# Slot rows of a routed MoE layer gathered by a token list, in place of rows scattered into slots

### What is the reference?

```python
x = x + attn(cond(x, mask, ...))            # two attention blocks, x is 32 x 64 x 256, float32
# mixture of experts: T = 2048 tokens, H = 256, E = 8 experts, K = 2, M = 128, 2 shared experts
topk_w, topk_idx = jax.lax.top_k(scores, K)
gp = _leaky(jnp.einsum('th,ehm->etm', x, w_gate))
up = jnp.einsum('th,ehm->etm', x, w_up)
y_all = jnp.einsum('etm,emh->eth', gp * up, w_down)
y_sel = y_all[topk_idx, jnp.arange(T)[:, None], :]
y = (y_sel * topk_w[..., None]).sum(1).reshape(b, s, h)
y = y + _leaky(hidden_states @ sw_gate) * (hidden_states @ sw_up) @ sw_down
x = x + relu(y @ W1 + b1) @ W2 + b2
```

### Which lines change?

The zero fill and the scatters go. SyncE stores x1 in token order in DRAM, in four parts. VectorE builds for each (token, choice) two one-hot rows: of its place within the slot (128 wide) and of its slot (40 wide), the second multiplied by the token number. TensorE sums the 32 products of the two (40 columns each) into one 128 x 40 table, VectorE copies it to integers, and GpSimd gathers the two slots of each pair by indirect DMA with a column of it, into the same ring. For this the row numbers within the slots are computed earlier on VectorE (`slot_ends`, `slot_rows`), the table's block addresses go, and the slot's experts are computed after the token list. Slots have no zero rows any more: unused rows hold token 0, and nothing reads their result.

```diff
-        tab_row = sb('tab_row', [P, SLOTS], I32)
+        token_at = sb('token_at', [P, SLOTS], U32)
+        iota_p = sb('iota_p', [P, P])
+        first_row = sb('first_row', [P, SLOTS])
+        token_id = sb('token_id', [P, NT])
...
-            zero_v = xdram.ap().rearrange('(c q p) d -> c p q d', c=ZPARTS, p=P)
-            with e.Fori(0, ZPARTS) as x:
+            with e.Fori(0, E) as x:
                 e.wait_ge(sems['unit'], due(x + NS))
                 load_unit(gate_e, up_e, down_e, bass.ds(x, 1))
-                e.dma_start(zero_v[bass.ds(x, 1), :, :, :].rearrange('c p q d -> p (c q) d'), zrow[:, :].rearrange('p (o d) -> p o d', o=1).to_broadcast([P, ROWS // P // ZPARTS, D])).then_inc(sems['st_zero'], 16)
-            with e.Fori(ZPARTS, E) as x:
-                e.wait_ge(sems['unit'], due(x + NS))
-                load_unit(gate_e, up_e, down_e, bass.ds(x, 1))
+            x1_v = xdram.ap().rearrange('(t p) d -> p t d', p=P)
+            for g in range(G):
+                e.wait_ge(sems['x1'], due(TG * (g + 1)))
+                e.dma_start(x1_v[:, g * TG:(g + 1) * TG, :], xs[:, g * TG:(g + 1) * TG, :]).then_inc(sems['st_x1'], 16)
             out_v = out.rearrange('(t two) s d -> (two s) t d', two=2)
-
-            def load_slots(s):
-                if s >= XQ:
-                    e.wait_ge(sems['bx_t'], due(s - XQ + 1))
-                for t in range(2):
-                    row_j = e.value_load(tab_row[0:1, 2 * s + t:2 * s + t + 1], min_val=0, max_val=ROWS - P)
-                    e.dma_start(xq[:, s % XQ, t, :], xdram.ap()[bass.ds(row_j, P), :]).then_inc(sems[f'ld_xq{s % XQ}'], 16)
 
             def store_slots(s):
                 e.wait_ge(sems['by'], due(s + 1))
                 e.dma_start(ydram.ap()[2 * s * P:2 * (s + 1) * P, :].rearrange('(t p) d -> p t d', p=P), yb[:, s % 2, :, :]).then_inc(sems[f'st_y{s % 2}'], 16)
-            e.wait_ge(sems['tab'], 2)
-            e.wait_ge(sems['st_x'], 16 * 2 * NT)
-            for s in range(XQ):
-                load_slots(s)
             e.wait_ge(sems['unit'], due(U))
+            e.wait_ge(sems['inv'], 1)
             for c in range(KD):
                 e.dma_start(fstage[:, c, :], kp('f_W1')[:, c, :]).then_inc(sems['ld_f'], 16)
-            for s in range(PAIRS2 + 2):
-                if s + XQ < PAIRS2:
-                    load_slots(s + XQ)
-                if s >= 2:
-                    store_slots(s - 2)
-                if s == 9:
+            for s in range(PAIRS2):
+                store_slots(s)
+                if s == 7:
                     for c in range(2):
                         e.wait_ge(sems['f_l'], due(c + 1))
                         e.dma_start(fstage[:, c, :].rearrange('p (k n) -> p k n', n=D), kp('f_W2')[:, c * 4:c * 4 + 4, :]).then_inc(sems['ld_f'], 16)
...
-            e.wait_ge(sems['st_zero'], 16 * ZPARTS)
-            for b, (t0, n) in enumerate(BATCHES):
-                e.wait_ge(sems['pos'], due(b + 1))
-                for t in range(t0, t0 + n):
-                    for r in range(2):
-                        e.indirect_dma_start(out=xdram.ap()[:, :], out_offset=bass.IndirectOffsetOnAxis(ap=posi[:, t, r:r + 1], axis=0), in_=xs[:, t, :], in_offset=None).then_inc(sems['st_x'], 16)
+            e.iota(iota_p[:, :], pattern=[[1, P]], base=0, channel_multiplier=0, allow_small_or_imprecise_dtypes=True)
+            e.iota(first_row[:, :], pattern=[[P, SLOTS]], base=0, channel_multiplier=0, allow_small_or_imprecise_dtypes=True)
+            e.iota(token_id[:, :], pattern=[[P, NT]], base=0, channel_multiplier=1, allow_small_or_imprecise_dtypes=True).then_inc(sems['p_inv'], 1)
             split_unit(U - 1)
+
+            def gather_x(s):
+                if s >= XQ:
+                    e.wait_ge(sems['bx_t'], due(s - XQ + 1))
+                    e.wait_ge(sems[f'ld_xq{s % XQ}'], 32 * (s // XQ))
+                for t in range(2):
+                    e.indirect_dma_start(out=xq[:, s % XQ, t, :], out_offset=None, in_=xdram.ap()[:, :], in_offset=bass.IndirectOffsetOnAxis(ap=token_at[:, 2 * s + t:2 * s + t + 1], axis=0)).then_inc(sems[f'ld_xq{s % XQ}'], 16)
+            e.wait_ge(sems['inv'], 1)
+            e.wait_ge(sems['st_x1'], 16 * G)
+            for s in range(PAIRS2):
+                gather_x(s)
+
...
-                e.tensor_copy(posi[:, ts, :], posf[:, ts, :]).then_inc(sems['pos'], 1)
+                rlink(e.tensor_copy(posi[:, ts, :], posf[:, ts, :]))
...
+            def places_one_hot(b):
+                t0, n = BATCHES[b]
+                ts = slice(t0, t0 + n)
+                rlink(e.tensor_scalar(topi[:, ts, 0:2], posi[:, ts, :], P - 1, None, ALU.bitwise_and))
+                rlink(e.tensor_copy(topf[:, ts, 2:4], topi[:, ts, 0:2]))
+                if b == 0:
+                    e.wait_ge(sems['p_inv'], 1)
+                e.tensor_tensor(place_of[:, ts, :, :], iota_p[:, :].rearrange('p (a b q) -> p a b q', a=1, b=1).to_broadcast([P, n, 2, P]), topf[:, ts, 2:4].rearrange('p t (r o) -> p t r o', o=1).to_broadcast([P, n, 2, P]), ALU.is_equal).then_inc(sems['one_hot'], 1)
+
+            def slots_one_hot(b):
+                t0, n = BATCHES[b]
+                ts = slice(t0, t0 + n)
+                if b == 0:
+                    rlink(e.tensor_tensor(topf[:, :, 4:6], posf[:, :, :], topf[:, :, 2:4], ALU.subtract))
+                rlink(e.tensor_tensor(slot_of[:, ts, :, :], first_row[:, :].rearrange('p (a b j) -> p a b j', a=1, b=1).to_broadcast([P, n, 2, SLOTS]), topf[:, ts, 4:6].rearrange('p t (r o) -> p t r o', o=1).to_broadcast([P, n, 2, SLOTS]), ALU.is_equal))
+                flat = 'p t r j -> p t (r j)'
+                e.tensor_tensor(slot_of[:, ts, :, :].rearrange(flat), slot_of[:, ts, :, :].rearrange(flat).bitcast(F32), token_id[:, ts].rearrange('p (t o) -> p t o', o=1).to_broadcast([P, n, 2 * SLOTS]), ALU.mult).then_inc(sems['one_hot'], 1)
+
+            def slot_ends():
                 e.wait_ge(sems['rank_t'], NB)
                 counts = batch_bank(NB - 1)[:, BANK - E:BANK].rearrange('p (e o) -> p e o', o=1)
 
                 rlink(e.scalar_tensor_tensor(nt_gt[:, :, :], iota_j[:, 0:16].rearrange('p (o k) -> p o k', o=1).to_broadcast([P, E, 16]), float(P), counts.to_broadcast([P, E, 16]), ALU.mult, ALU.is_lt))
                 rlink(e.reduce_sum(nt[:, :], nt_gt[:, :, :], AX_X))
                 rlink(e.tensor_tensor_scan(ends[:, :], rmask[0][:, 0, 1:1 + E], nt[:, :], 0.0, ALU.mult, ALU.add))
+                rlink(e.tensor_tensor(shift[:, :], ends[:, :], nt[:, :], ALU.subtract))
+                rlink(e.scalar_tensor_tensor(shift[:, :], iota_e[:, :], -float(CAP // P), shift[:, :], ALU.mult, ALU.add))
+
+            def slot_rows():
+                rlink(e.scalar_tensor_tensor(rk[:, :, :], shift[:, :].rearrange('p (e o) -> p e o', o=1).to_broadcast([P, E, NT]), float(P), rk[:, :, :], ALU.mult, ALU.add))
+                rlink(e.tensor_tensor(rprod[:, :, :, :], oh[:, :, :, :], rk[:, :, :].rearrange('p e (t o) -> p t o e', o=1).to_broadcast([P, NT, 2, E]), ALU.mult))
+                rlink(e.reduce_sum(posf[:, :, :], rprod[:, :, :, :], AX_X))
+
+            def token_list():
+                e.wait_ge(sems['inv_t'], 1)
+                e.tensor_copy(token_at[:, :], bank[1][:, 0:SLOTS]).then_inc(sems['inv'], 1)
+
+            def slot_experts():
                 rlink(e.tensor_tensor(ended[:, :, :], iota_j[0:1, :].rearrange('p (j o) -> p j o', o=1).to_broadcast([1, SLOTS, E]), ends[0:1, :].rearrange('p (o e) -> p o e', o=1).to_broadcast([1, SLOTS, E]), ALU.is_ge))
                 rlink(e.reduce_sum(slot_e[:, :], ended[:, :, :], AX_X))
                 rlink(e.scalar_tensor_tensor(slot_d[:, :], slot_e[:, :], float(E - 1), powers[:, :], ALU.min, ALU.mult))
                 rlink(e.reduce_sum(slot_w[:, :], slot_d[:, :].rearrange('p (w n) -> p w n', n=WORD), AX_X))
+                e.tensor_copy(yrow[:, :, :], posf[:, :, :])
                 e.tensor_copy(tab_w[0:1, :], slot_w[:, :]).then_inc(sems['tab'], 1)
-                rlink(e.tensor_tensor(begun[:, :, :], ended[:, :, :], nt[0:1, :].rearrange('p (o e) -> p o e', o=1).to_broadcast([1, SLOTS, E]), ALU.mult))
-                rlink(e.reduce_sum(slot_s[:, :], begun[:, :, :], AX_X))
-                rlink(e.scalar_tensor_tensor(slot_r[:, :], slot_e[:, :], float(CAP // P), slot_s[:, :], ALU.mult, ALU.subtract))
-                rlink(e.tensor_tensor(slot_p[:, :], slot_r[:, :], iota_j[0:1, :], ALU.add))
-                e.tensor_scalar(tab_row[0:1, :], slot_p[:, :], float(P), None, ALU.mult).then_inc(sems['tab'], 1)
-
-            def row_table():
-                rlink(e.tensor_tensor(shift[:, :], ends[:, :], nt[:, :], ALU.subtract))
-                rlink(e.scalar_tensor_tensor(shift[:, :], iota_e[:, :], -float(CAP // P), shift[:, :], ALU.mult, ALU.add))
-                rlink(e.scalar_tensor_tensor(rk[:, :, :], shift[:, :].rearrange('p (e o) -> p e o', o=1).to_broadcast([P, E, NT]), float(P), rk[:, :, :], ALU.mult, ALU.add))
```

(44 more changed lines are left out.)

### What does the profiler show before the change?

The page is one execution under the profiler, slowest core; times in us unless marked ns, Lnnn a source line. Parts: engine busy times, 40 slices in busy tenths (PEclk is TensorE's granted clock), DMA queues, the critical chain, the costliest instruction groups (busy, mean ns, idle before and its releaser), DMA issues.

```text
span 536.0 us, 11845 instructions
## 1 busy us (share of the span) xinstructions
PE 473.7 (88%) x3961; PEld 422.1 (79%) x3961; DVE 373.8 (70%) x943; ACT 259.6 (48%) x542; POOL 270.9 (51%) x245
## 2 busy tenths in 40 slices
PE   3845889989999999999989896799989579999997
PEld 1734779878899988898889785589989359898986
DVE  5865999989999999999875557557674434444522
ACT  3325675536666565565642312347565224454442
POOL 3747868766987878787830677500000533425100
PEclk9966999989999999999997988879999969999999
DMA  8370106519091640010010222255762211212011
GB/s 263 88 190 5 27 1 199 167 45 319 0 299 63 218 144 29 0 29 1 1 31 1 83 105 95 92 190 183 233 194 98 86 38 54 80 41 91 29 40 39
DMA packets 51615, 52.17 MB, mean 97 GB/s; under 512 B 6644, under 2 KB 49014, under 8 KB 51576
## 3 DMA queue, kind: packets, MB, share of 16 engines
q1 hardware_dynamic: 47956, 42.98, 25.2%
q0 software_dynamic: 3072, 8.39, 4.8%
q10 hardware_dynamic: 548, 0.28, 0.2%
HBM read 22.03 MB, written 29.62 MB: 96 GB/s over the span
## 4 chain that ended last, share of the span: by engine, by line
PE 65%; DVE 10%; issue 6%; ACT 6%; DMA 5%; POOL 5%; SPq 2%; DVEq 0%; ACTq 0%; POOLq 0%
PE bank L312 11%; PE bank L314 10%; PE bank L313 10%; PE bank L317 5%; PE bank L318 5%; PE bank L1361 4%; POOL slot_x L562 3%; PE bank L1641 3%; PE bank L1386 2%; PE bank L1429 2%; PE bank L1325 2%; PE bank L1374 2%; ACT qT L645 2%; PE bank L1337 1%; POOL yg L571 1%
## 5 line engine op out<-in xcount | busy, mean ns | idle before, releaser
L571 POOL DMA_INDIRECT yg<-slot_y,yrow x32 | 34.2, 1068 | 119.8 <-DMA slot_y<-yb 75.0
L549 POOL TENSOR_TENSOR rn<-sc,half 128x6 f32<-128x6 f32 (+1 forms) x48 | 60.6, 1276 | 10.3 <-DVE sc L1008 10.2
L1242 DVE TENSOR_TENSOR hl<-hw,hh 128x512 fp32r<-128x512 f32 x32 | 22.2, 692 | 57.5 <-ACT hw L812 57.5
L544 POOL TENSOR_TENSOR sim<-sim,mx 128x1040 f32<-128x1040 f32 x16 | 31.3, 1955 | 39.1 <-DVE mx L992 39.1
L810 ACT ACTIVATE hh<-bank,late 128x512 fp32r<-128x512 f32 x32 | 22.0, 688 | 54.0 <-PE bank L1641 41.8
L312 PE MATMUL bank<-wqkv_h,xnT_h 128*128 128x384 f32 x96 | 38.9, 405 | 7.7 <-DVE sim L985 7.7
L670 ACT ACTIVATE sq<-bank 128x384 f32<-128x384 f32 (+1 forms) x48 | 22.7, 474 | 42.2 <-PE bank L314 24.1
L517 POOL TENSOR_TENSOR biasm<-bias,mneg 128x1040 f32<-128x1040 f32 x16 | 37.6, 2350 | 3.9 <-DMA bias<-rel_scratch 3.9
L562 POOL DMA_INDIRECT slot_x<-xs,posi x32 | 31.9, 998 | 11.8 <-issue 9.1
L317 PE MATMUL bank<-wout_h,oT_h 128*128 128x256 f32 x128 | 33.2, 296 | 2.6 <-DVE oT_l L1024 2.6
L535 POOL TENSOR_TENSOR pr<-pe,rden 128x1024 f32<-128x1024 f32 x16 | 30.4, 1903 | 9.2 <-DVE rden L1030 4.6
(11 more groups left out here) (311 smaller groups left out, 1582.8 us busy)
## 6 DMA issues: line engine op xcount, KB each, us to landing
slot_x<-zrow SPq DMA_DIRECT2D x4, 4352.0 KB, 14.4
xq<-slot_x SPq DMA_DIRECT2D x40, 128.0 KB, 2.1
slot_y<-yb SPq DMA_DIRECT2D x20, 256.0 KB, 2.3
fstage<-in_f_W SPq DMA_DIRECT2D x4, 512.0 KB, 4.0
out<-p_all SPq DMA_DIRECT2D x8, 256.0 KB, 2.1
xs<-in_x SPq DMA_DIRECT2D x1, 1536.0 KB, 10.6
raw_out<-in_c_Wout SPq DMA_DIRECT2D x1, 1024.0 KB, 8.8
stage<-in_m_wgate SPq DMA_DIRECT2D x8, 128.0 KB, 2.2
```

What stands on the lines that cost most here:

```text
L544: e.tensor_tensor(sim[:, :, :], sim[:, :, :], mx[:, :].rearrange('p (h o) -> p h o', o=1).to_broadcast([P, H, NK]), ALU.subtract).then_inc ...
L549: e.tensor_tensor(rn[:, lo:hi], sc[:, lo:hi], half[:, lo:hi], ALU.pow).then_inc(sems['rn'], 1)
L571: e.indirect_dma_start(out=yg[:, g % 2, r, t, :], out_offset=None, in_=ydram.ap()[:, :], in_offset=bass.IndirectOffsetOnAxis(ap=yrow[:, g ...
```

### How long did it take before?

| what | us |
|---|---|
| time, median of 3 (lowest, highest) | 540.7 (537.81, 542.38) |
| the profiled execution | 537.79, span 536.0 |
| PE / DVE / ACT / POOL busy over the span | 473.7 / 373.8 / 259.6 / 270.9 |
| 4 zero fills, 4352 KB each, issue to landing | 14.4 each (issued 86.3 to 179.3) |
| 32 scatters, first to last start | 299.9 to 340.94 |
| read of one slot (128 KB), issue to landing, median | 2.1 |
| start to start of slot pairs in the steady part (transposes at 359.67 and 362.47) | 2.80 |
| start to start of two narrow router matmuls (L1449 at 306.18, L1450 at 306.29) | 0.11 |
| VectorE's slot table, L1118 to L1130 | 325.39 to 329.41 |
| VectorE's idle time ahead of L1162 at 339.11 | 5.67 |
| VectorE's idle time between L1158 (ends 311.50) and L1068 (starts 313.19) | 1.70 |
| first gate/up product of the slot pairs (L312) | 351.13 |

### Did it help?

Change in run time: +0.69%.

The changed kernel takes 543.85 us (median of 42 runs, 540.50 to 547.04) against 539.76 us before (42 runs, 535.24 to 542.98). The ratio is 1.0069, with a 95% interval of 1.0053 to 1.0085: about 3.7 us slower.

What follows compares the result with a forecast made beforehand. GpSimd's scatters were taken as the bound between attention and slot pairs, at most about 4.5 us to win; against some 9 us of new VectorE work, partly offset, the first gate/up moves -1 to +3 us, likeliest +1: 541 us, range 535 to 547.

Steps and rivals of the forecast that it cites:

- within 1%: Whole kernel: time within 1% of before, chance 0.58; faster by over 1% 0.19, slower by over 1% 0.23.
- The scatter tail as the limit before: Between attention and slot pairs: GpSimd's scatters, one every 1.27 us, bound the kernel; at most about 4.5 us to win.
- The zero fills cost nothing: During the attention: the zero fills run beside it, so they cost nothing.
- VectorE's list work on the path: Ahead of shared units 1 to 3 in VectorE's order: some 9 us added, last shared unit ends at 347 to 350.
- The list was ready: Before the slot stage: token list ready near 337 to 340, first pair gathered about 5 us later, before TensorE needs it.
- The first slot product: Start of the slot stage: first gate/up between 350.3 and 354 against 351.1, -1 to +3 us, likeliest near +1.
- The sums as 3.6 us, up to twice that: TensorE's token table: 32 narrow matmuls take 3.6 us at 0.11 us each, up to twice that at half clock.
- The slot stage keeps its pace: Slot stage: two gathers per pair take 2.54 us, less than the pair's 2.80, with four pairs ahead; no slowdown.
- everything behind is unchanged: Behind the first gate/up products of the slots: everything stays as before, no change in time.
- The strongest way to the other side: VectorE's one-hots fit its waits, shared units end as before, pairs start at full clock: 4 to 6 us go, 535.5 us.

### Why was the prediction right, and where its sum was off?

**Main cause, shown.** The change takes away about 6.3 us and puts about 10 us in their place. With the making of the token list alone left out (its one-hots on VectorE, its sums on TensorE, and the wait for them) and the gathers kept, the kernel took 533.07 us, a ratio of 0.9883 to the kernel before: that is what dropping scatters, contiguous reads and zero fill is worth, the cost of gathers and of the store of x1 already taken off. The whole change stands at 1.0069. The difference between the two ratios, 0.0186 of 540 us, is 10 us for making the list, with an uncertainty of about 3 us from the intervals. The list work stands in VectorE's program order ahead of the shared experts' products, and TensorE waits for those products. Leaving out the two largest one-hots (of the places, 2.29 us each) made it 7.7 us faster (0.9926 to the kernel before); computing these two a second time made it 4.2 us slower (1.0146, with an uncertainty as large). In the traces the list work is 6.7 us of the stretch from the rank sums (TensorE's first matmul for the ranks of the second batch of tokens, which both kernels have) to the first slot product. The rest of the 10 us isn't located; it is within the uncertainty, and the four runs without the list work had a mean granted clock of 0.958, against 0.948 with it.

**That it would end within 1%, with a small loss likelier than a gain: right.** 541 us was forecast with a range of 535 to 547; 543.85 was measured. Forecast was a step of +0.3 us from a median of 540.7, measured +3.7 us by the ratio: inside the range, but ten times the step.

**The scatter tail as the limit before, worth 4.5 us and a little more with the clock: right in kind, small in size.** With neither list work nor gathers, the stretch from the rank sums to the first slot product took 25.3 us against 32.4 before: 7.1 us. TensorE's granted clock over 320 to 340 us was 0.83 before and 1.00 in that run.

**The zero fills cost nothing: the traces agree, within their spread.** 17.4 MB of fill are no longer written during the attention. Its last add began at 304.07 us before and at 304.82 after; in the six other traces without fills it began at 302.91 to 304.39.

**VectorE's list work on the path: right, sized well in the stretch.** The sum had some 9 us added and 1.7 of them hidden, so 7.3 beside 1.6 us of table work that goes. Between a trace with the list work and one without, both with the clock at 0.68 before the stretch, lie 6.7 us (32.0 against 25.3). One step of the sum doesn't follow: 9 less 1.6 less 1.7 us, added to the 345.8 us at which TensorE's last shared matmul began, give 351.5, while the prediction put 347 to 350 without saying what takes the rest. It began at 350.06. The list was ready at 337.7, as forecast (337 to 340). The first slot product was forecast between -1 and +3 us from 351.1, likeliest +1; it came at 354.59, +3.5 us. This point was mis-sized, and the stretch is not to blame: from the rank sums on it lasted 0.4 us less than before. What was missed is that the rank sums themselves came 3.9 us later in this execution, 0.75 us of it already at the attention's end.

**What made the rank sums late: TensorE's clock, not the one-hots.** In the traced execution of the changed kernel the clock was 0.68 over 304 to 320 us, against 0.89 in the one before. The first one-hot (2.29 us from 312.24 on) fell into VectorE's idle time while TensorE was busy throughout. In all six traces with the clock at 0.68 there, the rank sums come 17.73 to 17.75 us behind the attention's last add, whether that one-hot is made once, twice or not at all: it is not on the path. With the clock at 1.00 it is 13.06 us, in the kernel before 14.63. A program that is the same as another up to that point, but for how slots are filled afterwards, had the clock at 1.00 once and at 0.68 once, and the rank sums at 315.97 and 321.20. So the fall there comes and goes between executions. Averaged over whole runs the clock differs little: the mean granted clock was 0.9482 for the changed kernel and 0.9493 over 36 runs of the kernel before, in which runs at 0.946 took 542.1 us and runs at 0.952 took 538.3 us. At that slope, 0.0011 are 0.7 us of the 3.7, an estimate. The single pair of traces has 3.1 of its 5.5 us in this place. What stays open: behind the rank sums that pair differs by only 1.6 us, so about 2 of the 3.7 us aren't explained by what lies there, and a mean over the run nets a fall here against a higher clock elsewhere (0.99 against 0.83 over 320 to 340 us in the pair). Six of the seven traces without the scatters have 0.68 at 304 to 320 us, the one trace of the kernel before has 0.89. Whether the change makes that fall likelier wasn't tested.

**The sums as 3.6 us, up to twice that: right as a duration, wrong as a cost.** The 32 matmuls took 3.50 us, 0.11 each. Without them the kernel was 1.7 us faster (ratio 1.0037), less than its uncertainty of 2 us, and the stretch in the trace no shorter (32.6 us against 32.0), because TensorE then waited for VectorE. The Trainium skill, page "TensorE: Matmul & The Clock Gate", section "LDWEIGHTS (loading the stationary operand)", puts a load of 128 columns at about 128 / 1.2 = 107 ns. The measured 0.109 us from one to the next of these matmuls, each with a load of 128 columns and 40 columns of output, agrees.

**"The slot stage keeps its pace" and "everything behind is unchanged": wrong by 1.4 to 1.9 us.** The gathers did keep up, every ordinary pair takes 2.8 us as before. But the store of a pair's output beside the load of the second dense weight took 7.3 us instead of 4.9, and ScalarE waited 2.70 us for it instead of 1.24. With contiguous reads in place of gathers, and the list still made, the kernel took 540.1 us, ratio 1.0012 (0.9978 to 1.0045) against 1.0069 (1.0053 to 1.0085): 3.1 us less, with an uncertainty of 2. From the first to the last slot output it is 56.66 to 59.32 us in five traces with gathers and 55.57 to 56.38 in three with contiguous reads. So filling by gathers costs something, together with the order of SyncE's transfers that goes with it. How much is open: without the list work the two ways came out alike in the medians of four runs (0.9883 and 0.9885), though not in the traces (59.21 against 56.04 us). Part of the cost is the clock. In three of the five traces with gathers it fell right behind ScalarE's wait for the store (0.79 over 8 us, 0.63 over 9, 0.76 over 7); in the three with reads it was 1.00 from 360 to 420 us.

**The strongest way to the other side did not come.** It had the one-hots fit into VectorE's waits. VectorE was busy 17.98 of 20 us from 320 to 340 us with the list work, 14.51 without it: there was not enough room.

**Open.** Leaving out the two place one-hots saved 7.7 us, of which the trace explains 2.3 by the pass that is on the path. A further 2.4 us are the higher clock at the start of the slots. Whether shorter waits of TensorE made that clock, or chance did, was not separated. One trace shows the first at another place: with the two one-hots computed twice, TensorE was busy 2.48 of 5 us over 325 to 330 us and its clock was 0.60 in the 5 us behind; in the changed kernel it was busy 3.97 of 5 us and the clock stayed at 1.00. The mean clocks of the runs (0.9549 without these one-hots, 0.9482 with them, 0.9445 with them twice) go the way of the first.

### What carries over to other kernels?

Where a long data movement is replaced by computing an index, count the index work on the engine that does it and look at what stands behind it in that engine's order: here some 10 us of list work, most of it on a full VectorE, outweighed the 6.3 us won without the scatters, while GpSimd stood idle for 32 us. An operation costs by what waits for it, not by its length: the same 2.29 us pass was free in one place and on the path in the other, 3.5 us of TensorE matmuls made the stretch no longer, and a longer wait of TensorE cost a lower clock besides. Before reading a difference of a per cent from two traces, compare the granted clock of the stretches ahead of the change, and take points inside the trace that both programs share.

### What did the runs show of the hardware?

- TensorE's clock was at its lower level, 1.2 GHz, over 310 to 315 us in six of the eight traces (0.50), in two of them while TensorE was busy 16.00 of 16 us from 304 to 320. Ahead of that, at 290 to 300 us, it had been busy 6.59 to 7.07 of 10 us in these six, and 7.76 of 10 us in the one that stayed at 1.00. It is worth 4.7 us at that place: from the attention's last add to the rank sums it took 17.73 to 17.75 us in the six, and 13.06 in the one.
- A longer wait of TensorE for VectorE lowered its clock in one pair of traces: busy 2.48 of 5 us over 325 to 330 and granted 0.60 in the next 5 us, against 3.97 of 5 us and 1.00. The same products then took 0.43 us each in place of 0.23.
- A gather of 128 rows of 1 KB takes GpSimd 1.25 us from start to start (0.95 busy, 0.30 between), and 3.4 us (median) from issue to landing, 3.7 to 3.9 in the four other traces with gathers; the contiguous read of the same size by SyncE lands in 2.1 us before, and in 2.5 us with rows of the token-order copy.
